# Two narrow attentions whose maxima and tiles follow a written-out order, with a butterfly feed-forward's weights multiplied out by GpSimd during the first of them

## The chip, the cores and the metric

The kernel runs on one core of a Trainium2 chip. The metric is the device time of one execution in microseconds (us), the median of several runs. The engines are named as in the profile: PE is TensorE's matmul (PEld its weight load), DVE is VectorE, ACT is ScalarE, POOL is GpSimd, and SP is SyncE, which here issues the DMAs. Every engine works through its own program in order. A wait on a semaphore holds everything behind it on that engine.

## The reference, cut to what matters

The reference is two layers of a small transformer over 2048 tokens of 128 features. Every step is `x = x + step(layernorm(x))`. Layer 0 has a narrow causal attention "a", a butterfly feed-forward, a narrow causal attention "b" and the same feed-forward once more. Layer 1 has a diagonal attention, a quantized feed-forward, a wide attention and the quantized feed-forward again; the change doesn't touch them.

```python
# attention a (b: the same with scores + lambda * (tanh(Q) J) tanh(K)); 16 heads, d = 8
qkv = x @ in_proj_w.T + in_proj_b
scores = einsum('bqhd,bkhd->bhqk', q, k) * d ** (-0.5)
scores = where(mask, -inf, scores)          # causal
attn = softmax(scores, axis=-1)
ctx = einsum('bhqk,bkhd->bqhd', attn, v)
return ctx @ out_proj_w.T + out_proj_b
...
# butterfly feed-forward, D_HIDDEN = 512, 9 factors up and 9 down
def butterfly(y, weights, dim):
    for stage in range(weights.shape[0]):
        s = 2 ** stage
        a, b = halves of y in pairs i, i + s
        na = w[..., 0, 0] * a + w[..., 0, 1] * b
        nb2 = w[..., 1, 0] * a + w[..., 1, 1] * b
        y = the two put back in their places
    return y
h = einsum('bsd,dh->bsh', x, W_exp) + b_exp
h = gelu(butterfly(h, up_weights, 512) + up_bias)
y = einsum('bsh,hd->bsd', butterfly(h, down_weights, 512), W_con) + b_con + down_bias
```

The butterflies are linear, so the kernel multiplies their factors into the two weight matrices once (`f_w` from `f_exp`, and `f_con`), and into the bias row `f_bexp`. Both uses of the feed-forward then run with two plain products.

## The kernel before, in words

`narrow_attention` (L269) runs once for each kind. It projects, cuts q and k into three bf16 parts each and stores the parts to DRAM (`q_parts`, `k_parts`). Then it goes through the 16 heads, and at the end it writes the attention's output (the block at L747).

In a head, the 2048 x 2048 causal scores are cut into 16 tiles `t` of 128 keys, and each tile's queries into pieces of up to 512: 40 pieces. For each piece PE makes a **score** (L538) into one of `SRING` = 3 banks, ACT takes its exponential into `pr` (L653), and POOL zeroes the upper triangle of the tile's diagonal square (`affine_select`, L522). When all pieces of a tile are there, PE **applies** the tile: up to four matmuls (L556), each into its own group of 32 columns, which sum the context and the denominator. `pr` holds `PRING` = 3 tiles. ACT copies the context out behind the first exponential of the next head (`take_context`, L645).

Each row's maximum has to be known before its scores, since it is subtracted inside the score's product. A head has `NM` = 17 **steps of maxima**: each makes two banks of unsubtracted scores with only the top parts, one on the upper 64 rows of the array (`qs`, `ks`) and one on the lower 64 (`qd`, `kd`) (L586; the causal mask of the diagonal steps at L578). DVE reduces them (L692), then brings the maxima together and cuts them into three bf16 parts (L696 to L707, "the cut"). PE turns these into rows (**the turn**, L594), ACT copies them (`take_turn`, L638), and SP moves them into the score's operands (`shift`). The 17 steps and the turn are 18 **slots**. Those for head h+1 are spread over the pieces of head h, and the first maxima step of head h+2 is issued `EARLY` = 6 slots ahead.

Three orders matter. On PE, per piece n of head h: the score of piece n + `AHEAD` (2), then as many slots as `pushed[n]` (even in the number of 128-squares done) asks for, then the tile if n was its last piece. On SP, per head: `keep` (the context's stores of the head before), `shift`, and, once the head's scores and maxima are through, `stage(h+3)`: ten DMAs that copy the parts into the operands, the full rows (`qs`, `ks`) before the top rows (`qd`, `kd`). On POOL, per head: sixteen affine selects, with the copies of the values (`values`, L512) behind the fifth.

`prepare_ffn` (L787 to L857) stands between attention "a" and the next layer norm. Its two tables (`bf_tu`, `bf_td`, each 9 factors of two rows of 512 for 128 partitions, 4608 KB) are loaded in the output block. DVE multiplies the up factors into `f_exp` and the bias row, POOL the down factors into `f_con` (two mults and an add a factor, L808 and the line behind it). Then PE turns the row (L846) and `f_con` (L851), and DVE copies both.

Of the kernel before, what the change touches and what calls it, by code (L numbers as in the profile page):

```python
# [268 lines left out]
def narrow_attention(k, w, dram, kind, tables=None):  # L269
# [17 lines left out]
    with ExitStack() as phase:  # L287
# [127 lines left out]
        pieces, maxima_steps = pieces_of_head(), maxima_of_head()  # L415
        NP, NM = len(pieces), len(maxima_steps)
        AHEAD, SRING, PRING, BUFS = 2, 3, 3, 3
# [21 lines left out]
        n_stage = 2 * (len(all_rows) + len(top_rows))  # L439
        staged = [k.sig(f"na_staged{b}") for b in range(BUFS)]  # L440
        scored, exped, applied, vstaged = k.sig("na_scored"), k.sig("na_exped"), k.sig("na_applied"), k.sig("na_vstaged")
# [5 lines left out]
        with ExitStack() as ctx:  # L447
# [12 lines left out]
            mt = k.sb("na_mt", [PARTS * TT, P], BF16, ctx=ctx)  # L460

            with nc.Block() as block:
                @block.sync
                def _(sp):
                    def stage(h):

                        b = h % BUFS
                        for to_q, to_k, first, some in ((qs, ks, 0, all_rows), (qd, kd, TOP, top_rows)):
                            for i, n, at in some:
                                r = slice(first + at, first + at + n * rows)  # L470
                                one = q_parts[i:i + 1, h, 0:rows, :]
                                sp.dma_start(to_q[r, b, :], one.broadcast_to([n, rows, S])).then_inc(staged[b].sem, 16)
                                sp.dma_start(to_k[r, b, :], k_parts[0:n, h, 0:rows, :]).then_inc(staged[b].sem, 16)
# [16 lines left out]

                    sp.wait_ge(cleared.sem, cleared.base + 4)
# [17 lines left out]
                def _(pool):  # L509
# [6 lines left out]
                    for h in range(2):  # L516
                        values(h)
                    for h in range(H):
                        for t in range(TT):
# [3 lines left out]
                                                    pattern=[[1, P]], channel_multiplier=-1).then_inc(masked.sem, 1)  # L523
                            if t == 4 and 1 <= h < H - 1:
# [4 lines left out]
                def _(pe):  # L529
# [31 lines left out]
                    def maxima(h, j):  # L561
# [13 lines left out]
                        two = maxima_steps[j]  # L575
# [39 lines left out]
                    for h in range(H):  # L615
                        done = 0
                        for n in range(NP):
# [5 lines left out]
                            while done < pushed[n]:  # L623
                                head, r = divmod(EARLY - 1 + done, NM + 1)
# [3 lines left out]
                            if n == last_piece[pieces[n][0]]:  # L628
                                apply(h, pieces[n][0])

                @block.scalar
                def _(act):
# [15 lines left out]
                    for h in range(H):  # L648
                        for n, (t, q, m) in enumerate(pieces):
# [7 lines left out]
                            if n == TURN_STEP + AHEAD and h + 1 < H:  # L657
# [58 lines left out]
            for b in range(BUFS):  # L716
                staged[b].passed(16 * n_stage * len(range(b, H, BUFS)))
            vstaged.passed(H)
# [14 lines left out]
            cleared.passed(4)  # L733


    loads = butterfly_tables(k, dram, tables) if tables else []
    with ExitStack() as ctx:
# [39 lines left out]
    return [table for table, _, _ in loads]  # L777
# [3 lines left out]
def butterfly_tables(k, dram, ctx):  # L781

    return [(k.sb(name, [P, STAGES, 2, FF], ctx=ctx), dram[src], k.sig(signal))
            for name, src, signal in (("bf_tu", "f_up", "bf_tabled"), ("bf_td", "f_down", "bf_down_tabled"))]


def prepare_ffn(k, w, tu, td):  # L787
# [3 lines left out]
    tabled, up, rowed, down = k.sig("bf_tabled"), k.sig("bf_up"), k.sig("bf_row"), k.sig("bf_down")  # L791
    down_tabled, turned, turn_out = k.sig("bf_down_tabled"), k.sig("bf_turned"), k.sig("bf_turn_out")
    with ExitStack() as ctx:
        yu = [k.sb(f"bf_yu{n}", [P, FF], ctx=ctx) for n in range(2)]
        yd = [k.sb(f"bf_yd{n}", [P, FF], ctx=ctx) for n in range(2)]
        yb = [k.sb(f"bf_yb{n}", [1, FF], ctx=ctx) for n in range(2)]
        half = {n: [k.sb(f"bf_{n}{i}", [rows, FF], ctx=ctx) for i in range(2)]
                for n, rows in (("hu", P), ("hd", P), ("hb", 1))}

        def stage(eng, sem, n, s, table, rows, src, parts, dst):  # L800

            size = 2 ** s
            pairs = src.rearrange("p (n i s) -> p n i s", i=2, s=size)
            if n:
                eng.wait_ge(sem.sem, sem.base + 3 * n)
            for i in range(2):
                spread = pairs[:, :, i:i + 1, :].broadcast_to([rows, FF // (2 * size), 2, size])
                eng.tensor_tensor(parts[i].rearrange("p (n i s) -> p n i s", i=2, s=size), spread,  # L808
                                  table[0:rows, s, i, :].rearrange("p (n i s) -> p n i s", i=2, s=size),
                                  ALU.mult).then_inc(sem.sem, 1)  # L810
            eng.wait_ge(sem.sem, sem.base + 3 * n + 2)
            eng.tensor_tensor(dst, parts[0], parts[1], ALU.add).then_inc(sem.sem, 1)

        with nc.Block() as block:
            @block.gpsimd
            def _(pool):
                pool.wait_ge(down_tabled.sem, down_tabled.base + 16)
                at = w["f_con"]
                for n, s in enumerate(reversed(range(STAGES))):
                    stage(nc.gpsimd, down, n, s, td, P, at[:, :], [h[:, :] for h in half["hd"]], yd[n % 2][:, :])  # L820
                    at = yd[n % 2]

            @block.vector
            def _(dve):
                dve.wait_ge(tabled.sem, tabled.base + 16)
                at, row = w["f_exp"], w["f_bexp"]
                for s in range(STAGES):
                    to = w["f_w"] if s == STAGES - 1 else yu[s % 2]
# [1161 lines left out]
```

## Time and profile before

| | |
|---|---|
| median of 3 runs | 3907.9 us (3907.22 to 3912.62) |
| the profiled execution | 3914.91 us, its span 3913.2 us |
| mean granted TensorE clock | 0.834 of full speed |
| busy in the span | PE 3275.3, DVE 2780.0, ACT 2138.6, POOL 1505.4 us |

The profiled execution is a run of its own, so it has its own time; the rows below are of it. Busy times are those of the whole span, over stages with different limits; what bounds a stage is to be read from that stage.

### The profile page before, as it was taken

The numbers are of one execution on the slowest core, as the hardware profiler recorded it, in microseconds if no ns is written. First come the engines' busy times: TensorE is split into PE (matmuls) and PEld (weight loads), VectorE is DVE, ScalarE is ACT, GpSimd is POOL, SyncE is SP. The second block draws the span as 40 slices with busy tenths as digits, with TensorE's granted clock in tenths as the row PEclk, the third lists the DMA queues.
The fourth block names the chain that finished last, engine by engine and source line by source line (L and its number), as shares of the span: only waits on it lengthen the run. The fifth ranks groups of instructions, "written<-read, shape, count | busy, mean of one in ns | idle before, by whom it ended". The sixth has DMA issues, their size and how long they took to land. (4 is left out here: it accounts for less than half of the span.)

```text
span 3913.2 us, 49445 instructions
## 1 busy us (share of the span) xinstructions
PE 3275.3 (84%) x15263; PEld 981.8 (25%) x15263; DVE 2780.0 (71%) x3745; ACT 2138.6 (55%) x3405; POOL 1505.4 (38%) x1327
## 2 busy tenths in 40 slices
PE   2899981559999668888886699999999999999996
PEld 1222220212222221111114233333333333333333
DVE  4777748467777349999996577776777777767675
ACT  1567660326666449999994144444444444444443
POOL 1111115201111100000002177777777777777772
PEclk7899985769999765555557599999999999999997
DMA  3111102211111021111200000000000000000000
GB/s 118 38 41 50 41 22 114 65 49 52 47 48 45 25 45 16 14 18 12 18 6 1 0 1 1 1 1 1 1 1 1 1 1 1 1 1 1 1 1 11
DMA packets 72314, 88.92 MB, mean 23 GB/s; under 512 B 47477, under 2 KB 57720, under 8 KB 70841
## 3 DMA queue, kind: packets, MB, share of 16 engines
q1 hardware_dynamic: 72088, 86.23, 8.7%
q8 instruction: 136, 2.23, 0.2%
q14 instruction: 58, 0.47, 0.0%
q0 software_dynamic: 32, 0.00, 0.0%
HBM read 67.97 MB, written 17.83 MB: 22 GB/s over the span
## 5 line engine op out<-in xcount | busy, mean ns | idle before, releaser
L1542 POOL TENSOR_TENSOR wi_acc<-wi_acc,wi_pr 128x1024 f32<-128x1024 f32 x448 | 1098.3, 2471 | 195.3 <-ACT wi_pr L1743 194.1
L1743 ACT ACTIVATE wi_pr<-ps,wi_undo 128x1024 f32<-128x1024 f32 x512 | 567.9, 1113 | 752.7 <-PE ps L1568 723.1
L1801 DVE TENSOR_REDUCE wi_pmax<-ps 128x1 f32<-128x512 f32 x1088 | 717.4, 687 | 251.1 <-PE ps L1602 244.5
L653 ACT ACTIVATE na_pr<-ps 128x512 f32<-128x512 f32 (+3 forms) x1280 | 612.8, 535 | 289.6 <-PE ps L538 286.2
L692 DVE TENSOR_REDUCE na_pmax<-ps 128x8 f32<-128x1024 f32 x480 | 580.9, 1220 | 220.5 <-PE ps L586 213.1
L1039 PE MATMUL ps<-di_qs,di_ks 72*128 72x512 bf16 x1024 | 529.0, 621 | 89.0 <-ACT ps L1067 27.7
L1050 DVE TENSOR_REDUCE di_m_head<-ps 128x1 f32<-128x1024 f32 x512 | 580.6, 1210 | 16.6 <-PE ps L1039 14.3
L1577 PE MATMUL ps<-wi_pr,wi_v 128*64 128x512 f32 x2048 | 567.1, 633 | 12.8 <-DVE wi_ou L1838 12.8
L1067 ACT ACTIVATE ps<-ps,di_m_head 128x1024 f32<-128x1024 f32 x512 | 557.1, 1088 | 27.1 <-DVE di_m_head L1050 27.1
L522 POOL TENSOR_SCALAR_AFFINE_SELECT na_pr<-na_pr 128x128 f32<-128x128 f32 x512 | 149.6, 292 | 888.0 <-ACT na_pr L653 883.2
L538 PE MATMUL ps<-na_qs,na_ks 75*128 75x512 bf16 (+7 forms) x1280 | 390.3, 362 | 21.5 <-ACT na_pr L653 11.4
L1602 PE MATMUL ps<-wi_kk,wi_qq 128*128 128x512 f16 x1088 | 375.5, 396 | 21.9 <-DVE wi_kk L1793 15.9
L556 PE MATMUL ps<-na_pr,na_vs 128*32 128x256 f32 (+3 forms) x3712 | 388.2, 436 | 2.2 <-ACT na_pr L653 1.0
L222 POOL TENSOR_TENSOR ln_rs<-ln_ve,nhalf 128x4 f32<-128x4 f32 x32 | 32.3, 1009 | 827.8 <-DVE ln_nm L216 827.0
L1565 PE MATMUL ps<-wi_qq,wi_kk 128*128 128x512 f16 x1028 | 320.5, 395 | 26.1 <-issue 16.1
L586 PE MATMUL ps<-na_ks,na_qs 64*128 64x512 bf16 (+2 forms) x832 | 221.7, 324 | 132.3 <-DMA na_kd<-k_parts 109.7
L1568 PE MATMUL ps<-wi_ql,wi_kh 66*128 66x512 f16 x1028 | 317.2, 390 | 0.0
L586 PE MATMUL ps<-na_kd,na_qd 64*128 64x512 bf16 (+2 forms) x832 | 221.8, 324 | 0.0
L1039 PEld LDWEIGHTS ps<-di_qs,di_ks 72*128 72x128 bf16 x1024 | 67.6, 110 | 549.6 <-ACT ps L1067 534.1
L538 PEld LDWEIGHTS ps<-na_qs,na_ks 75*128 75x128 bf16 (+1 forms) x1280 | 93.0, 97 | 374.0 <-ACT na_pr L653 292.5
L1602 PEld LDWEIGHTS ps<-wi_kk,wi_qq 128*128 128x128 f16 x1088 | 78.3, 97 | 404.9 <-DVE wi_pmax L1801 372.8
L1542 POOL TENSOR_TENSOR wi_acc<-wi_pr 128x1024 f32<-128x1024 f32 x32 | 75.1, 2347 | 253.0 <-ACT wi_pr L1743 253.0
(274 smaller groups left out, 2989.3 us busy)
## 6 DMA issues: line engine op xcount, KB each, us to landing
q_parts<-na_qp SPq DMA_DIRECT2D x9, 512.0 KB, 3.8
k_parts<-na_kp SPq DMA_DIRECT2D x9, 512.0 KB, 4.1
na_qs<-q_parts SPq DMA_DIRECT2D x48, 96.0 KB
na_ks<-k_parts SPq DMA_DIRECT2D x48, 96.0 KB
bf_tu<-f_up SPq DMA_DIRECT2D x1, 4608.0 KB, 17.8
bf_td<-f_down SPq DMA_DIRECT2D x1, 4608.0 KB, 28.2
di_qs<-dq_parts SPq DMA_DIRECT2D x144, 32.0 KB
di_ks<-dk_parts SPq DMA_DIRECT2D x144, 32.0 KB
```

The source lines that it names most:

```text
L538: mm = nc.tensor.matmul(out, ks[0:KROWS, h % BUFS, t * P:(t + 1) * P], qs[0:KROWS, h % BUFS, q:q + m], start=True, stop=True)
L586: mm = nc.tensor.matmul(ps[:, at + half, col:col + count * P], q_side[r, b, i * P:(i + 1) * P], k_side[r, b, first * P:(first + count) * P ...
L653: nc.scalar.activation(pr[:, (h * TT + t) % PRING, q:q + m], ps[:, (h * NP + n) % SRING, 0:m], ACT.Exp).then_inc(exped.sem, 1)
L692: nc.vector.tensor_reduce(to, ps[:, b:b + 2, :].rearrange("p a (n l) -> p (a n) l", l=P), AX.X, ALU.max).then_inc(max_out.sem, 1)
L1039: mm = nc.tensor.matmul(ps[:, HB * (n % SLOTS) + j, :], ks[0:rows, b, c * P:(c + 1) * P], qs[0:rows, b, chunk(HB * half + j)], start=True, ...
L1050: nc.vector.tensor_reduce(m_head[:, b, n:n + 1], ps[:, at:at + HB, :], AX.XY, ALU.min).then_inc(lowest.sem, 1)
L1067: nc.scalar.activation(piece, piece, ACT.Exp, bias=m_head[:, b, n:n + 1], scale=-1.0, accum_out=t_head[:, b, n:n + 1]).then_inc(exped.sem, 1)
L1542: nc.gpsimd.tensor_tensor(part, so_far, pr[:, n % RING, :], ALU.add).then_inc(summed.sem, 1 + (n == 3) * NH)
L1577: mm = nc.tensor.matmul(ps[g * HD:(g + 1) * HD, OUTB + half, :], vf[:, buf, t, :], lanes(pr[:, n % RING, :], g), start=(t == 0), stop=(t = ...
L1602: nc.tensor.matmul(out, qq[:, buf, i * P:(i + 1) * P], kk[:, buf, chunk(c)], start=True, stop=True).then_inc(given.sem, 1)
L1743: nc.scalar.activation(pr[:, n % RING, :], ps[:, slot(n):slot(n) + 2, :].rearrange("p a b -> p (a b)"), ACT.Exp, scale=undo[:, b:b + 1]).t ...
L1801: nc.vector.tensor_reduce(pmax[:, j:j + 1], take(e0 + j, first), AX.X, ALU.max).then_inc(took_v.sem, 1)
```

## The change

**A written order, for both kinds.** `pushed` goes. Two tables say behind which piece PE issues how many slots, and which tiles. At a piece the score comes first as before, then the tiles, then the slots; before, the slots stood ahead of the tile. `turn_after` is the piece of the turn, taken from the tables. `PRING` is 4. `stage` copies the top rows first, with semaphores of their own (`topped`), and the first maxima step of a head waits for both.

**The weave, in kind "a" only.** SP's `factors(s)` loads one up and one down factor (512 KB each) into one of two tables, behind the shift of heads 0 to 8. In heads 1 to 9 POOL issues one of nine `tensor_tensor` operations behind each of the first nine affine selects: three for `f_w`, three for `f_con`, three for the one-row `f_bexp`. `butterfly_tables` and `prepare_ffn` go; `finish_ffn` keeps PE's turns and DVE's copies.

```diff
-        AHEAD, SRING, PRING, BUFS = 2, 3, 3, 3
+        AHEAD, SRING, PRING, BUFS = 2, 3, 4, 3
...
-        blocks = [sum(m for _, _, m in pieces[:n + 1]) // P for n in range(NP)]
-        pushed = [(NM + 1) * b // blocks[-1] for b in blocks]
-        TURN_STEP = next(n for n in range(NP) if pushed[n] > NM + 1 - EARLY)
+        slots_after = {1: 1, 2: 1, 5: 2, 10: 2, 15: 2, 19: 2, 25: 1, 28: 1, 31: 1, 34: 2, 36: 2, 39: 1}
+        tiles_after = {4: (0,), 8: (1,), 12: (2,), 16: (3,), 22: (4, 5), 28: (6,), 31: (7, 8), 35: (9, 10, 11), 39: (12, 13, 14, 15)}
...
-                        for to_q, to_k, first, some in ((qs, ks, 0, all_rows), (qd, kd, TOP, top_rows)):
...
+                        for i, n, at in top_rows:
...
+                            sp.dma_start(kd[r, b, :], k_parts[0:n, h, 0:rows, :]).then_inc(topped[b].sem, 16)
+                        for i, n, at in all_rows:
...
+                    def factors(s):
...
+                        if s >= 2:
+                            sp.wait_ge(folded.sem, folded.base + 9 * (s - 1))
+                        for n, (name, at) in enumerate((("f_up", s), ("f_down", STAGES - 1 - s))):
+                            sp.dma_start(tables[s % 2][:, n, :, :], dram[name][at].partition_broadcast(P)
+                                         ).then_inc(tabled[s % 2].sem, 16)
...
+                        if woven and h < STAGES:
+                            factors(h)
...
+                    def fold(s):
...
+                        pool.wait_ge(tabled[s % 2].sem, tabled[s % 2].base + 32 * (s // 2 + 1))
...
+                        folding = fold(h - 1) if woven and 1 <= h <= STAGES else iter(())
...
+                            next(folding, None)
...
+                            pe.wait_ge(topped[b].sem, topped[b].base + 16 * n_top * (h // BUFS + 1))
...
-                            while done < pushed[n]:
-                                head, r = divmod(EARLY - 1 + done, NM + 1)
+                            for t in tiles_after.get(n, ()):
+                                apply(h, t)
+                            for _ in range(slots_after.get(n, 0)):
+                                head, r = divmod(done, NM + 1)
...
-                            if n == last_piece[pieces[n][0]]:
-                                apply(h, pieces[n][0])
...
-                for table, rows, tabled in loads:
-                    sp.dma_start(table[:, :, :, :], rows.partition_broadcast(P)).then_inc(tabled.sem, 16)
...
+def weave_stage(nc, pool, n, s, table, parts, src, dst, rows, sem):
...
+    for i in range(2):
+        pool.wait_ge(sem.sem, sem.base + 3 * n + (i if i else 0))
...
+        nc.gpsimd.tensor_tensor(parts[i][0:rows, :].rearrange("p (n i s) -> p n i s", i=2, s=size), spread,
+                                table[0:rows, i, :].rearrange("p (n i s) -> p n i s", i=2, s=size), ALU.mult
+                                ).then_inc(sem.sem, 1)
+        yield
+    pool.wait_ge(sem.sem, sem.base + 3 * n + 2)
+    nc.gpsimd.tensor_tensor(dst, parts[0][0:rows, :], parts[1][0:rows, :], ALU.add).then_inc(sem.sem, 1)
+    yield
...
-            prepare_ffn(k, w, *narrow_attention(k, w, dram, "a", tables))
+        narrow_attention(k, w, dram, "a")
+        finish_ffn(k, w)
```

In the changed kernel the lines are: score L575, tile L593, mask L616, maxima L624, turn L632, affine select L558, mult L827 and add L832 of the weave, values L535.

How the instructions move on PE around the turn, in the second head of attention "a", before (score L538, tile L556, maxima L586, turn L594; ps is PSUM, `na_pr` the exponentials, `na_mparts` the cut maxima):

```order
L538 MATMUL ps<-na_qs,na_ks 128x512 x2
L586 MATMUL ps<-na_ks,na_qs 128x512
L586 MATMUL ps<-na_kd,na_qd 128x512
L556 MATMUL ps<-na_pr,na_vs 32x256 x2
L556 MATMUL ps<-na_pr,na_vs 32x384 x2
L538 MATMUL ps<-na_qs,na_ks 128x128
L538 MATMUL ps<-na_qs,na_ks 128x512
L594 MATMUL ps<-identb,na_mparts 48x128
L538 MATMUL ps<-na_qs,na_ks 128x512
L556 MATMUL ps<-na_pr,na_vs 32x256 x3
L556 MATMUL ps<-na_pr,na_vs 32x384
```

And in the changed kernel at the same turn:

```order
L575 MATMUL ps<-na_qs,na_ks 128x512 x3
L593 MATMUL ps<-na_pr,na_vs 32x256 x2
L593 MATMUL ps<-na_pr,na_vs 32x384 x2
L624 MATMUL ps<-na_ks,na_qs 128x512
L624 MATMUL ps<-na_kd,na_qd 128x512
L575 MATMUL ps<-na_qs,na_ks 128x384
L575 MATMUL ps<-na_qs,na_ks 128x512
L575 MATMUL ps<-na_qs,na_ks 128x256
L593 MATMUL ps<-na_pr,na_vs 32x256 x3
L593 MATMUL ps<-na_pr,na_vs 32x384
L593 MATMUL ps<-na_pr,na_vs 32x256 x4
L632 MATMUL ps<-identb,na_mparts 48x128
```

The pair of maxima ahead of the turn (the last two lines of L586, the last two of L624) has three scores and seven tiles' matmuls more between itself and the turn, where before it had one tile and two scores.

PE at the end of the same head, whose last pieces have 256 and 128 queries; the 512s behind them are the next head's first. Before:

```order
L538 MATMUL ps<-na_qs,na_ks 128x256
L586 MATMUL ps<-na_ks,na_qs 128x512
L586 MATMUL ps<-na_kd,na_qd 128x512
L556 MATMUL ps<-na_pr,na_vs 32x128 x4
L538 MATMUL ps<-na_qs,na_ks 128x128
L556 MATMUL ps<-na_pr,na_vs 32x128 x3
L538 MATMUL ps<-na_qs,na_ks 128x512
L556 MATMUL ps<-na_pr,na_vs 32x128 x2
L538 MATMUL ps<-na_qs,na_ks 128x512
L586 MATMUL ps<-na_ks,na_qs 128x512
L586 MATMUL ps<-na_kd,na_qd 128x512
L556 MATMUL ps<-na_pr,na_vs 32x128
```

And in the changed kernel:

```order
L575 MATMUL ps<-na_qs,na_ks 128x256
L624 MATMUL ps<-na_ks,na_qs 128x512
L624 MATMUL ps<-na_kd,na_qd 128x512
L624 MATMUL ps<-na_ks,na_qs 128x512
L624 MATMUL ps<-na_kd,na_qd 128x512
L575 MATMUL ps<-na_qs,na_ks 128x128
L575 MATMUL ps<-na_qs,na_ks 128x512 x2
L593 MATMUL ps<-na_pr,na_vs 32x128 x10
L624 MATMUL ps<-na_ks,na_qs 128x512
L624 MATMUL ps<-na_kd,na_qd 128x512
L575 MATMUL ps<-na_qs,na_ks 128x512 x2
L624 MATMUL ps<-na_ks,na_qs 128x512
```

The last four tiles, before one by one between scores and maxima, now stand in one run (x10) behind the next head's second score.

POOL in the first two heads of attention "a" (`na_vtok` and `na_vs` are the values), before:

```order
L514 MEMSET na_vs 128x32x16
L515 MEMSET na_vs 128x32x8
L512 COPY na_vs<-na_vtok 128x16x8 x2
L522 AFFINE_SELECT na_pr<-na_pr 128x128 x21
L512 COPY na_vs<-na_vtok 128x16x8
L522 AFFINE_SELECT na_pr<-na_pr 128x128 x16
L512 COPY na_vs<-na_vtok 128x16x8
```

And in the changed kernel (`bf_table` holds the factors, `bf_half` the two products):

```order
L558 AFFINE_SELECT na_pr<-na_pr 128x128 x17
L827 TENSOR_TENSOR bf_half_75<-f_exp,bf_table_73 128x512
L558 AFFINE_SELECT na_pr<-na_pr 128x128
L827 TENSOR_TENSOR bf_half_76<-f_exp,bf_table_73 128x512
L558 AFFINE_SELECT na_pr<-na_pr 128x128
L832 TENSOR_TENSOR f_w<-bf_half_75,bf_half_76 128x512
L558 AFFINE_SELECT na_pr<-na_pr 128x128
L827 TENSOR_TENSOR bf_half_75<-f_con,bf_table_73 128x512
L558 AFFINE_SELECT na_pr<-na_pr 128x128
L827 TENSOR_TENSOR bf_half_76<-f_con,bf_table_73 128x512
L535 COPY na_vs<-na_vtok 128x16x8
L558 AFFINE_SELECT na_pr<-na_pr 128x128
```

Behind each of the second head's first affine selects now stands one operation of 128 x 512.

## Rows read from the trace of the kernel before

**Rows 1.** Windows of both attentions: length, PE, PEld, DVE, ACT, POOL, clock, DMA, GB/s.
```profile
235.50:264.08 28.58, 27.79 (x215) 7.72 (x213) 22.11 (x29) 19.93 (x44) 4.92 (x17) 1.00 0.14 45
930.00:960.00 30.00, 28.10 (x208) 7.50 (x207) 21.57 (x28) 19.11 (x42) 4.62 (x16) 0.94 0.18 49
```

**Rows 2.** Timeline of ACT: context copies, one per head, of heads 13, 0 and 13.
```profile
520.77 0.60 ACT L645 ACTIVATE na_us<-ps 128x512 f32<-128x512 f32 x1 [0.72 <-PE ps L556]
872.17 0.60 ACT L645 ACTIVATE na_us<-ps 128x512 f32<-128x512 f32 x1 [0.73 <-PE ps L556]
1259.23 0.60 ACT L645 ACTIVATE na_us<-ps 128x512 f32<-128x512 f32 x1 [0.73 <-PE ps L556]
```

**Rows 3.** Timeline of DVE and PE between the first attention and the layer norm.
```profile
612.00 1.29 DVE L808 TENSOR_TENSOR bf_hu<-f_exp,bf_tu 128x512 f32<-128x512 f32 x2 [0.30 <-PEq L742]
673.80 1.86 PE L846 MATMUL ps<-ones,bf_yb 1*128 1x1 f32 x8 [62.90 <-DVE bf_yb L812]
677.41 3.30 PE L161 MATMUL ps<-ident,XT 128*128 128x128 f32 x16 [0.70 <-PEq L814]
```

**Rows 4.** Timeline of PE in one head: start, length, engine, line, operation, shape, count.
```profile
237.21 1.06 PE L556 MATMUL ps<-na_pr,na_vs 128*32 128x512 f32 x8
238.21 0.55 PE L538 MATMUL ps<-na_qs,na_ks 75*128 75x512 bf16 x2
...
262.43 0.39 PE L538 MATMUL ps<-na_qs,na_ks 75*128 75x512 bf16 x1
262.76 0.39 PE L586 MATMUL ps<-na_ks,na_qs 64*128 64x512 bf16 x1
263.07 0.41 PE L556 MATMUL ps<-na_pr,na_vs 128*32 128x128 f32 x2
263.41 0.60 PE L538 MATMUL ps<-na_qs,na_ks 75*128 75x512 bf16 x2
263.95 0.39 PE L586 MATMUL ps<-na_kd,na_qd 64*128 64x512 bf16 x1
```

**Rows 5.** The same timeline: what PE waited for, with the idle time in brackets.
```profile
236.07 0.88 PE L538 MATMUL ps<-na_qs,na_ks 75*128 75x512 bf16 x2 [0.32 <-ACT na_pr L653]
...
254.07 0.24 PE L594 MATMUL ps<-identb,na_mparts 128*48 128x128 bf16 x1 [0.37 <-DVE na_mparts L707]
```

**Rows 6.** Timeline of ACT in the same head: exponentials and the context copy.
```profile
235.43 2.55 ACT L653 ACTIVATE na_pr<-ps 128x512 f32<-128x512 f32 x5
238.63 1.96 ACT L653 ACTIVATE na_pr<-ps 128x512 f32<-128x512 f32 x4 [0.65 <-PE ps L538]
...
263.52 0.60 ACT L645 ACTIVATE na_us<-ps 128x512 f32<-128x512 f32 x1 [0.73 <-PE ps L556]
```

**Rows 7.** Timeline of DVE: reduces of the maxima, at the start and in the head.
```profile
92.03 6.87 DVE L692 TENSOR_REDUCE na_pmax<-ps 128x8 f32<-128x1024 f32 x6
...
251.72 1.23 DVE L692 TENSOR_REDUCE na_tmax<-ps 128x8 f32<-128x1024 f32 x1 [0.86 <-PE ps L586]
...
263.19 1.22 DVE L692 TENSOR_REDUCE na_pmax<-ps 128x8 f32<-128x1024 f32 x1 [0.95 <-PE ps L586]
```

**Rows 8.** Second attention: SP's first staging transfer of two heads, PE's wait between.
```profile
870.17 0.75 SPq L472 DMA_DIRECT2D na_qs<-q_parts  x1
...
890.41 0.39 PE L586 MATMUL ps<-na_ks,na_qs 64*128 64x512 bf16 x1 [0.96 <-DMA na_kd<-k_parts]
...
899.34 0.76 SPq L472 DMA_DIRECT2D na_qs<-q_parts  x1
```

**Rows 9.** One line's durations (min/median/max), then the page's group of late reduces.
```profile
L808 POOL TENSOR_TENSOR bf_hd<-bf_yd,bf_td x16: 1482/1701/2908, 618.6 to 662.2; 128x512 f32<-128x512 f32 x16
L808 DVE TENSOR_TENSOR bf_hb<-bf_yb,bf_tu x16: 672/1737/1771, 621.9 to 672.4; 1x512 f32<-1x512 f32 x16
...
L1801 DVE TENSOR_REDUCE wi_pmax<-ps 128x1 f32<-128x512 f32 x1088 | 717.4, 687 | 251.1 <-PE ps L1602 244.5
```

**Rows 10.** DMA issues on the page: KB each, us to landing.
```profile
bf_td<-f_down SPq DMA_DIRECT2D x1, 4608.0 KB, 28.2
```

More of the change, by code:

```diff
@@ L266, in split_parts, with narrow_attention @@
     eng.tensor_tensor(parts[2], rest, parts[1], ALU.subtract).then_inc(sem, 1)
-def narrow_attention(k, w, dram, kind, tables=None):
+def narrow_attention(k, w, dram, kind):
     nc, ps, XT, XN = k.nc, k.ps, w["XT"], w["XN"]
@@ L460, in narrow_attention @@
             mt = k.sb("na_mt", [PARTS * TT, P], BF16, ctx=ctx)
+            woven = kind == "a"
+            if woven:
+                tables = [k.sb(f"bf_table{b}", [P, 2, 2, FF], ctx=ctx) for b in range(2)]
+                half = [k.sb(f"bf_half{i}", [P, FF], ctx=ctx) for i in range(2)]
+                tabled = [k.sig(f"bf_tabled{b}") for b in range(2)]
+                folded = k.sig("bf_folded")
             with nc.Block() as block:
@@ L733, in narrow_attention @@
             cleared.passed(4)
-    loads = butterfly_tables(k, dram, tables) if tables else []
+            if woven:
+                for b in range(2):
+                    tabled[b].passed(32 * len(range(b, STAGES, 2)))
+                folded.passed(9 * STAGES)
     with ExitStack() as ctx:
@@ L776, in narrow_attention @@
             s.passed(CH)
[L777 to L787, printed above, removed]
-    nc, ps = k.nc, k.ps
[L791 to L828, printed above, removed]
-                    stage(nc.vector, up, s, s, tu, P, at[:, :], [h[:, :] for h in half["hu"]], to[:, :])
-                    stage(nc.vector, rowed, s, s, tu, 1, row[0:1, :], [h[0:1, :] for h in half["hb"]], yb[s % 2][0:1, :])
-                    at, row = to, yb[s % 2]
-                first = COLS.index("f_up0")
-                dve.wait_ge(turned.sem, turned.base + 1)
-                nc.vector.tensor_tensor(w["f_b"][:, :], ps[:, 0, 0:FT], w["cols"][:, first:first + FT], ALU.add)
-                for f in range(FT):
-                    dve.wait_ge(turned.sem, turned.base + 2 + f)
-                    nc.vector.tensor_copy(w["f_wd"][:, f, :], ps[:, 1 + f, 0:P])
-                nc.vector.tensor_tensor(w["f_bo"][:, :], w["col"]("f_bcon"), w["col"]("f_bdown"), ALU.add)
-            @block.tensor
-            def _(pe):
-                pe.wait_ge(rowed.sem, rowed.base + 3 * STAGES)
-                row = yb[(STAGES - 1) % 2]
-                for f in range(FT):
-                    mm = nc.tensor.matmul(ps[:, 0, f:f + 1], row[0:1, f * P:(f + 1) * P], w["ones"][0:1, 0:1],
-                                          start=True, stop=True)
-                mm.then_inc(turned.sem, 1)
-                pe.wait_ge(down.sem, down.base + 3 * STAGES)
-                for f in range(FT):
-                    nc.tensor.transpose(ps[:, 1 + f, 0:P], yd[(STAGES - 1) % 2][:, f * P:(f + 1) * P],
-                                        w["ident"][:, :]).then_inc(turned.sem, 1)
-    tabled.passed(16)
-    down_tabled.passed(16)
-    for s in (up, rowed, down):
-        s.passed(3 * STAGES)
@@ new lines, in finish_ffn, with _ @@
+def finish_ffn(k, w):
+    nc, ps = k.nc, k.ps
+    turned = k.sig("bf_turned")
+    with nc.Block() as block:
+        @block.tensor
+        def _(pe):
+            for f in range(FT):
+                mm = nc.tensor.matmul(ps[:, 0, f:f + 1], w["f_bexp"][0:1, f * P:(f + 1) * P], w["ones"][0:1, 0:1],
+                                      start=True, stop=True)
+            mm.then_inc(turned.sem, 1)
+            for f in range(FT):
+                nc.tensor.transpose(ps[:, 1 + f, 0:P], w["f_con"][:, f * P:(f + 1) * P], w["ident"][:, :]
+                                    ).then_inc(turned.sem, 1)
+        @block.vector
+        def _(dve):
+            first = COLS.index("f_up0")
+            dve.wait_ge(turned.sem, turned.base + 1)
+            nc.vector.tensor_tensor(w["f_b"][:, :], ps[:, 0, 0:FT], w["cols"][:, first:first + FT], ALU.add)
+            for f in range(FT):
+                dve.wait_ge(turned.sem, turned.base + 2 + f)
+                nc.vector.tensor_copy(w["f_wd"][:, f, :], ps[:, 1 + f, 0:P])
+            nc.vector.tensor_tensor(w["f_bo"][:, :], w["col"]("f_bcon"), w["col"]("f_bdown"), ALU.add)
@@ L1905, in program @@
         weights_loaded(k)
-        with ExitStack() as tables:
-            prepare_ffn(k, w, *narrow_attention(k, w, dram, "a", tables))
+        narrow_attention(k, w, dram, "a")
+        finish_ffn(k, w)
         layernorm(k, w, XT, XN)
```

38 lines of the change are left out of this document (27 added, 11 removed).

## The prediction

> **What bounds the kernel now.** I read the busy time by windows first, then the start of the context copies (one per head), the timeline of PE, DVE and ACT in one steady head, the timeline between the first attention and the layer norm behind it, and SP's queue in the second attention.
>
> In a steady head of the first attention PE is busy 27.79 of 28.58 us at the full clock (2.4 GHz), DVE 22.11, ACT 19.93 and POOL only 4.92 [rows 1]. So PE sets the pace there. The copies confirm it: from 263.52 [rows 6] to 520.77 [rows 2] are nine heads of 28.58 us. In the second attention 872.17 to 1259.23 [rows 2] are thirteen heads of 29.77 us, with some stretches at a granted clock of 0.94 [rows 1]. Between the attention and the next layer norm PE does nothing: it waits 62.90 us for DVE's last factor of the row [rows 3].
>
> **What PE's time in a head is made of.** The program streams three kinds of matmul: scores (rows of the full array, the mask and the turn with them), maxima (two halves of 64 rows side by side), and tiles (four groups of 32 columns side by side). One score of 512 columns takes 0.33 us until the maxima matmul behind it starts (262.43 to 262.76). Two scores in a run take 0.54 (263.41 to 263.95). So a further score costs 0.21 to 0.22, and 0.10 of the 0.33 is the change of kind. Maxima to tile is the same: 0.31 (262.76 to 263.07). A tile with 512 columns in each group takes 1.00 with its change of kind (237.21 to 238.21), one with 128 takes 0.34 (263.07 to 263.41); between them I count 0.22 more for every 128 columns [rows 4].
>
> The Trainium skill, "TensorEngine Tiling", section Tiling Modes, says that a change of tiling mode drains the engine. "TensorE: Matmul & The Clock Gate", section Single matmul latency, puts the fixed part of a lone matmul at about 166 ns with the clock up; taken as the price of a change it would make, by estimate, 3.0 us of the 18 changes below instead of 1.8. The rows say 0.10 a change, so the row decides.
>
> **The uneven order.** I counted changes of kind in the two programs' order from one turn to the next: 57 per head before, 39 now. The matmuls and their columns are the same. Tiles stand in nine groups instead of sixteen, and maxima in twelve instead of seventeen. That is 18 x 0.10 = 1.8 us per head off PE's own time.
>
> The waits change too. Before, PE waits three times in a head. The first pair of scores waits for the exponentials behind the context copy: 0.32 idle ahead of it, and the pair lasts 0.88 where a free pair lasts 0.60. The turn waits 0.37 for DVE's cut of the maxima [rows 4, 5]. With the start-up that the idle column hides, these are 1.1 us. I walked the new order with running sums of these prices.
> - Head's start: the context copy follows the last tile by about 0.04 and holds ACT for a step of 0.5; exponentials of 512 step by 0.48 (five in 2.55), start 0.42 after their score (238.21 to 238.63) and last 0.60 [rows 4, 6]. Score 4 must wait for exponential 1, which stands behind the copy. That leaves about 0.2 us of wait.
> - The turn: DVE finishes its cut 1.1 us after the last reduce of the head's maxima (252.95 to the turn at 254.07, which waited for it) [rows 5, 7]. In the new order the last maxima are issued at piece 25 and the turn at piece 31, with a pass of tiles 6, 7 and 8 between. PE gets there some 1.3 us after DVE, so this wait goes.
> - Pairs of maxima: a reduce starts 0.43 after its matmul (262.76 to 263.19) and reduces in a row step by 1.13 (six in 6.87) [rows 4, 7]. From the first of the pair after piece 34 to the second of the pair after piece 36 PE has 2.78 us of other work; DVE is done with the second reduce after 0.43 + 1.13 + 0.09 + 1.22 = 2.87. A wait of 0.1 us, and another 0.1 at piece 2. The later pairs stand 2.7 us and more apart, above two steps of DVE.
>
> So 0.45 us of waits instead of 1.1, which makes the head 28.58 - 1.8 - 0.65 = 26.1 us (bounds: 25.7 with no wait, 27.3 if each pair waited as the first of rows 5 did). DVE's 22.11 still fits inside. The gain is 2.5 us in thirteen heads (32), and some 4 us more over head 0 and the last two, which have fewer slots: 36 us.
>
> **The weave, heads 1 to 9.** Nine TENSOR_TENSOR a head go onto POOL, one behind each of its first nine affine selects. They lasted 1.48 to 2.91 us beside DVE (median 1.70) [rows 9]; nine make 15 us, on top of 4.92, so POOL is at 20 of 26 us and no bound. What is queued behind each is the next tile's affine select, for which PE's tiles wait. First pieces of the early tiles are three or four exponentials apart, and every tile is now applied at least one piece after its last one, so I find no late mask. The cost I see is on DVE: the short operations with two SBUF inputs in the cut. A DVE operation of one row took 0.67 alone and 1.74 beside POOL [rows 9]. Two such stand in the cut; in the walk one of them meets the ninth operation, and DVE's queue behind it (the first reduces of the head after next) is up to 1.5 us late, of which PE sees perhaps 0.3. The large reduces read PSUM; the 1088 reduces of 512 columns late in the program kept to 687 ns beside a POOL that works without pause there [rows 9], so I cost them at nothing; if they were held, each would lose up to 1 us.
>
> The tables come in two transfers of 512 KB per head, behind the shift and ahead of the next staging. 2 x 4608 KB landed in 28.2 us [rows 10], so one MB takes about 3.1 us, most of it before staging starts. What may be late next is the staging of head h+3, needed by the first maxima after piece 28. Before, it lands in time in the first attention; I take 0.2 us a head. Weave and tables together: 9 x 0.5 = 5 us lost (bounds 0 and 20). First attention: -31 us.
>
> **The second attention** is paced by staging. SP starts it at 870.17 and PE's first maxima of that head wait until 890.41, 0.96 idle: 20.24 us. From there to the next staging start (899.34) it is 8.93 [rows 8]; the sum is the head, 29.17. The transfers are the same ten a head, only in another order, so I keep 20.24. The rest changes: the first maxima now stand after piece 28, and from there to the head's last score are three scores, tiles 7 and 8, the turn, three scores, a pair, a score, tiles 9 to 11, a score, a pair, a score. By the prices of rows 4 that is 6.1 us, with the 0.1 of wait and 0.25 to SP's start 6.45. The head is 20.24 + 6.45 = 26.7, just above PE's own 26.1; the remaining wait of some 0.6 is shorter than those after which the clock fell, so I expect no lost clock either. (29.77 - 26.7) x 13 = 40, and 4 for the other three heads: -44 us (bounds: 20 and 54).
>
> **The preparation.** DVE's first factor stands at 612.00, PE's first matmul of the block at 673.80, the next layer norm at 677.41 [rows 3]. The new block keeps PE's two steps and DVE's copies, 3.6 us, and can start them at 612.0: -61.8 us. Nothing takes its place, since POOL's 81 operations end in head 9 and the block comes after head 15.
>
> **Sum.** 62 + 31 + 44 = 137 off the profiled execution's 3914.9 makes 3778. That execution lies 7.0 above the median of the runs (3907.9) and 2.3 above their highest, so for the median I subtract the same from 3907.9 and round the gain down to 133, as the walks leave out small waits: **3775 us**.
>
> **Rivals.**
> - *The port holds DVE (chance 0.15).* If both two-input operations of the cut, and copies too, wait out a POOL operation, DVE is 3 us late in each woven head and PE sees 2 of them: 9 x 2 = 18 us more, 3793. For it: 1.74 against 0.67. Against it: POOL is idle half of the stretch in which the cut stands. The Trainium skill, "SBUF — State Buffer", section Who interferes with whom, says that a VectorE operation with two SBUF inputs and a GpSimd operation that reads SBUF exclude each other for a whole instruction, and that a reduce never contends; the 0.67 and 1.74 agree with the first.
> - *Staging paces both attentions (0.17).* If the tables push the first attention's staging past its slack (some 2 us) by 1.5, and the second's takes 21 instead of 20.24, nine heads lose 1.5 and sixteen 0.8: 26 us more, 3801; with pairs of maxima waiting 0.5 more as well, 3815.
> - *PE runs free (0.15).* No waits in the first attention and staging hidden in the second: 25.7 and 26.1, 10 and 10 us less: 3755.
> - *The order gains nothing (0.05).* If the 0.10 is no change of kind but work that moves along, only the preparation is saved: 3846.
> - *The clock falls (0.03, slower).* If the longer groups of tiles leave gaps after which PE is granted 1.2 GHz, a whole head at that clock takes some 20 us more. From seven such heads of 32 on the gain is gone; ten give 3975. The 0.94 windows of the second attention speak for it; against it, it stood at 1.00 where waits were under 0.7.
>
> My forecast has 0.45, with its own range 3762 to 3788. The range 3752 to 3815 leaves out the last two and tails. A measurement of this kernel can tell about 0.2% (8 us) from no change: faster 0.95, same 0.02, slower 0.03.
>
> **What would show it.** Context copies 26.1 us apart in late heads of the first attention (10 to 13) and about 0.5 more in heads 1 to 9; 26.7 in the second, with a short wait on the staging ahead of one maxima matmul per head; PE's wait ahead of the block after the attention gone, with 3.6 us from its first matmul to the layer norm; POOL near 20 us a head in heads 1 to 9. Wrong if copies are 27 us or more apart in heads without a weave (then the price of a change or the walk fails), if woven heads are over 1 us longer than unwoven ones, or if clock 0.5 shows inside an attention.

## The result, and the profile after

The changed kernel takes 3784.4 us (median, 3780.9 to 3787.3) against 3908.7 before: a ratio of 0.968, interval 0.9663 to 0.9697. The forecast was 3775, its range 3752 to 3815. The profiled execution took 3784.01 us, its span 3782.3; before these were 3914.91 and 3913.2. Divided at the context copies, the two spans differ like this (us):

| stretch | before | after | gain | forecast |
|---|---|---|---|---|
| start to the first attention's first copy, and on to its last | 149.2 + 427.1 | 145.7 + 390.0 | 3.5 + 37.1 | 31 |
| to the second attention's first copy | 295.9 | 231.8 | 64.1 | 62 |
| to its last copy | 437.8 | 410.2 | 27.7 | 44 |
| to the end | 2603.2 | 2604.8 | -1.5 | 0 |

So the sum hides two errors of opposite sign: the first attention gained 10 more than forecast, the second 16 less. That the time came within 10 us of the forecast is in part luck. (The profiled execution of before lies 6 us above its median, so the gains of the table add to 131 where the medians differ by 124.)

The busy time by windows of the changed kernel (length, PE, PEld, DVE, ACT, POOL, granted clock, DMA share, GB/s): a woven head and an unwoven one of the first attention, then two heads of the second. They answer to [rows 1].

```profile
303.67:329.83 26.16, 25.57 (x214) 8.63 (x213) 22.71 (x29) 19.60 (x43) 15.77 (x26) 1.00 0.26 87
434.88:460.83 25.95, 25.50 (x214) 8.63 (x213) 21.51 (x28) 19.60 (x43) 4.92 (x17) 1.00 0.14 48
850.68:877.91 27.23, 25.58 (x214) 8.64 (x213) 21.78 (x29) 19.62 (x44) 4.92 (x17) 1.00 0.19 55
906.82:936.19 29.37, 27.11 (x214) 9.05 (x213) 21.98 (x29) 19.66 (x44) 4.92 (x17) 0.94 0.17 50
```

In a steady head of the first attention PE is busy in all but 0.45 to 0.59 us. In the second it is idle for 1.65 in the one head shown; in the other the granted clock, a mean of its two levels (2.4 and 1.2 GHz), falls to 0.94 behind a wait of 1.76. The timeline of ACT gives the mean: thirteen heads of 27.87 us, where [rows 2] gave 29.77.

```profile
767.39 0.60 ACT L683 ACTIVATE na_us<-ps 128x512 f32<-128x512 f32 x1
1129.70 0.60 ACT L683 ACTIVATE na_us<-ps 128x512 f32<-128x512 f32 x1
```

The timeline of PE behind the first attention, which answers to [rows 3]: the block starts as soon as the output is through and the layer norm follows 3.57 us after it.

```profile
571.38 1.83 PE L845 MATMUL ps<-ones,f_bexp 1*128 1x1 f32 x8 [1.09 <-PEq L784]
...
574.95 3.64 PE L161 MATMUL ps<-ident,XT 128*128 128x128 f32 x16 [0.70 <-PEq L841]
```

DVE and POOL in the woven head above, from the two engines' timelines: DVE's reduce of SBUF (L721) runs inside an operation of the weave, the first operation of the cut (L738) starts inside the ninth and ends with it.

```profile
317.18 0.16 DVE L721 TENSOR_REDUCE na_tmax<-na_pmax 128x4 f32<-128x8 f32 x1
...
321.72 1.18 DVE L738 TENSOR_SCALAR na_mparts<-na_rmax 128x16 bf16<-128x16 f32 x1
```
```profile
316.15 1.27 POOL L832 TENSOR_TENSOR f_con<-bf_half,bf_half 128x512 f32<-128x512 f32 x1
...
321.61 1.25 POOL L832 TENSOR_TENSOR f_bexp<-bf_half,bf_half 1x512 f32<-1x512 f32 x1
```

And the staging of the second attention, which answers to [rows 8]: SP's first transfer of two heads, and between them PE's first maxima step.

```profile
794.41 0.76 SPq L479 DMA_DIRECT2D na_qd<-q_parts  x1
...
821.65 0.76 SPq L479 DMA_DIRECT2D na_qd<-q_parts  x1
```
```profile
815.13 0.39 PE L624 MATMUL ps<-na_ks,na_qs 64*128 64x512 bf16 x1 [1.22 <-DMA na_ks<-k_parts]
```

From staging's start to PE is 20.72 us here, from there to the next start 6.52.

### The profile page after: what moved, and what is told of

Its sections match the earlier page's. It is cut to its first block and busy times, and to the rows that moved or that the text cites. A ratio compares the mean times of both kernels' runs of the same rounds, so it can differ in the third digit from the quotient of the medians.

```text
span 3782.3 us, 49438 instructions
## 1 busy us (share of the span) xinstructions
PE 3203.7 (85%) x15231; PEld 1014.0 (27%) x15263; DVE 2715.9 (72%) x3691; ACT 2129.9 (56%) x3405; POOL 1554.3 (41%) x1381
## 5 line engine op out<-in xcount | busy, mean ns | idle before, releaser
L691 ACT ACTIVATE na_pr<-ps 128x512 f32<-128x512 f32 (+3 forms) x1280 | 602.7, 538 | 231.7 <-PE ps L575 184.9
L730 DVE TENSOR_REDUCE na_pmax<-ps 128x8 f32<-128x1024 f32 x480 | 568.2, 1219 | 136.2 <-PE ps L624 130.3
L1043 PE MATMUL ps<-di_qs,di_ks 72*128 72x512 bf16 x1024 | 529.0, 621 | 90.0 <-ACT ps L1071 27.8
L558 POOL TENSOR_SCALAR_AFFINE_SELECT na_pr<-na_pr 128x128 f32<-128x128 f32 x512 | 149.5, 292 | 701.3 <-ACT na_pr L691 701.2
L575 PE MATMUL ps<-na_qs,na_ks 75*128 75x512 bf16 (+7 forms) x1280 | 342.2, 356 | 15.6 <-DMA na_qs<-na_mt 9.7
L593 PE MATMUL ps<-na_pr,na_vs 128*32 128x256 f32 (+3 forms) x3712 | 339.6, 428 | 0.6 <-POOL na_pr L558 0.6
L624 PE MATMUL ps<-na_ks,na_qs 64*128 64x512 bf16 (+2 forms) x832 | 205.9, 324 | 144.6 <-DMA na_ks<-k_parts 113.9
L624 PE MATMUL ps<-na_kd,na_qd 64*128 64x512 bf16 (+2 forms) x832 | 205.9, 324 | 0.0
L575 PEld LDWEIGHTS ps<-na_qs,na_ks 75*128 75x128 bf16 (+1 forms) x1280 | 94.0, 97 | 288.7 <-ACT na_pr L691 218.9
```

The costliest lines, as they stand in the source:

```text
L575: mm = nc.tensor.matmul(out, ks[0:KROWS, h % BUFS, t * P:(t + 1) * P], qs[0:KROWS, h % BUFS, q:q + m], start=True, stop=True)
L624: mm = nc.tensor.matmul(ps[:, at + half, col:col + count * P], q_side[r, b, i * P:(i + 1) * P], k_side[r, b, first * P:(first + count) * P ...
L691: nc.scalar.activation(pr[:, (h * TT + t) % PRING, q:q + m], ps[:, (h * NP + n) % SRING, 0:m], ACT.Exp).then_inc(exped.sem, 1)
L730: nc.vector.tensor_reduce(to, ps[:, b:b + 2, :].rearrange("p a (n l) -> p (a n) l", l=P), AX.X, ALU.max).then_inc(max_out.sem, 1)
L1043: mm = nc.tensor.matmul(ps[:, HB * (n % SLOTS) + j, :], ks[0:rows, b, c * P:(c + 1) * P], qs[0:rows, b, chunk(HB * half + j)], start=True, ...
```

## The experiments

**Order and weave apart.** The changed kernel without the weave:

```diff
-            woven = kind == "a"
+            woven = False
...
-        narrow_attention(k, w, dram, "a")
-        finish_ffn(k, w)
+        with ExitStack() as made:
+            prepare_ffn(k, w, *narrow_attention(k, w, dram, "a", made))
```

> The changed kernel's order, staging and fourth tile buffer, with the preparation back behind the first attention and no weave. If the three parts add up, as I think: every steady head of the first attention takes 25.95 us (the changed kernel's heads without a weave), the way from the first attention's last context copy to the second's first is 64 us longer again, and the time is about 3784 + 64 - 2 = 3846 us. Rival: the weave costs the first attention nothing or the tables delay its staging; then heads 1 to 9 stay at 26.17 here or fall below 25.95. The second attention should be the same 27.9 us a head as in the changed kernel, since nothing of the weave is in it.

Measured 3840.3 us, ratio 0.9817 (0.9793 to 0.9841). Eleven of the heads 1 to 13 of the first attention take 25.94 to 25.97 us; two are longer (26.47 and 27.26, the latter by a wait of 1.1 for the shift). The way between the attentions is 294.5, 62.8 longer. The second attention came to 27.3 a head, not to the 27.9 that I expected: no clock was lost there, although PE waited up to 1.76 us for the staging.

The kernel before with the weave:

```diff
+                        if woven and h < STAGES:
+                            factors(h)
...
+                        folding = fold(h - 1) if woven and 1 <= h <= STAGES else iter(())
...
+                            next(folding, None)
```

> The kernel before with only the weave: even order, three tile buffers, full rows staged first. Expected: the 64 us of the preparation go, heads 10 to 13 of the first attention stay at 28.58 us, and heads 1 to 9 get 0.2 to 0.9 longer, because there a tile is applied right behind its last piece and its affine select can stand behind a 1.26 us operation; time 3847 to 3853 us, second attention unchanged at 29.8 a head. Rival: the weave is free in any order; then heads 1 to 9 stay at 28.58 and the time is 3845. Second rival: the even order has no room for it, heads over 1.5 us longer, 3858 or more.

Measured 3877.6 us, ratio 0.991 (0.9891 to 0.9928), some 25 above the end of what I expected. Unwoven heads stay at 28.58, woven ones take 31.7 on average. The two ratios multiply to 0.973 where both changes together give 0.968, so each is worth more with the other. The timelines of DVE, POOL and PE in the first woven head, and its window, show why:

```profile
166.62 1.04 DVE L731 TENSOR_SCALAR na_mparts<-na_rmax 128x16 bf16<-128x16 f32 x1
...
168.16 1.20 DVE L738 TENSOR_TENSOR na_mparts<-na_mrest,na_mparts 128x16 bf16<-128x16 f32 x1
```
```profile
166.37 1.26 POOL L821 TENSOR_TENSOR bf_half<-f_bexp,bf_table 1x512 f32<-1x512 f32 x1
...
168.07 1.25 POOL L826 TENSOR_TENSOR f_bexp<-bf_half,bf_half 1x512 f32<-1x512 f32 x1
```
```profile
169.41 0.24 PE L625 MATMUL ps<-identb,na_mparts 128*48 128x128 bf16 x1 [2.31 <-DVE na_mparts L738]
```
```profile
148.34:181.79 33.45, 30.72 (x214) 7.92 (x214) 25.08 (x29) 19.94 (x42) 16.07 (x27) 0.90 0.20 69
```

Two operations of the cut are held by two of the weave: each starts inside one and ends with it. PE stands before the turn, which waits for the cut, for 2.31 us, and the granted clock of the head falls to 0.90. This is my rival of the port, and it is here the whole difference: set against an unwoven head of the same run, PE falls behind by 1.94 us at the turn and by 2.93 at the lower clock behind it, and nowhere else. In the written order three scores and two tiles (eight matmuls) stand between the pair of maxima ahead of the turn and the turn, where the even order has two scores and one tile (four), and the turn does not wait. To test it, the last two operations were moved out of the cut:

```diff
-                            next(folding, None)
+                            if t < 7 or t in (12, 14):
+                                next(folding, None)
```

> The kernel before with the weave (even order, three tile buffers), with the eighth and ninth operation behind the thirteenth and fifteenth affine select instead of the eighth and ninth. In the run with the weave alone the eighth and ninth held two operations of DVE's cut for 1.04 and 1.20 us, PE's turn waited 2.3 us and the clock fell after it; woven heads took 29.3 to 34.6 us. If that overlap is the whole loss of the even order, woven heads take 28.6 to 28.9 us now, with no clock lost. Rival: the affine selects that stand behind the operations, or the tables, cost the most; then woven heads stay above 29.3.

Measured 3859.5 us in one run. Woven heads take 29.53, the clock stays at 1.00 and the cut's operations at 0.17. So 2.2 of the 3.1 us a head are gone. The other 0.9 is new, and mine: the summary of PE's waits in one head shows that the moved operations now delay the masks of short tiles (the turn's 0.4 is there in unwoven heads too).

```profile
PE ps L588 <- POOL na_pr L552: 0.8, 1, 0.8
PE ps L626 <- DVE na_mparts L739: 0.4, 1, 0.4
```

The same in the changed kernel, with one operation moved:

```diff
-                            next(folding, None)
+                            if t < 8 or t == 12:
+                                next(folding, None)
```

> The changed kernel with the weave's ninth operation of a head behind the thirteenth affine select instead of the ninth, so that no operation of GpSimd's weave lies in DVE's cut of the maxima. If the 0.22 us that a woven head is longer (26.17 against 25.95) come from the one cut operation of 1.18 us instead of 0.175, that operation is 0.175 again, PE's pair of maxima behind piece 36 starts 0.21 earlier, and steady woven heads take 25.95. Rival: the tables' transfers or the masks cost it; then they stay at 26.17.

Measured 3782.4 us in one run, no different in the whole; but four woven heads in a row take 25.95 to 25.98, and the cut's operation is never longer than 177 ns. The other five take 26.3 to 27.8; in two of them PE waits 0.7 and 0.9 us for the staging, and why was not tried. Set against an unwoven head, PE's instructions in a woven head of the changed kernel fall behind at one place only, by 0.21 us, at the first maxima step behind piece 34, which waits for the reduce that stands behind the cut. That is the weave's cost in a steady head.

**What a change of kind costs.** Tiles one by one again, and in another kernel slots spread evenly again:

```diff
-        tiles_after = {4: (0,), 8: (1,), 12: (2,), ...
+        tiles_after = {last_piece[t]: (t,) for t in range(TT)}
```
```diff
-        slots_after = {1: 1, 2: 1, 5: 2, 10: 2, ...
+        pushed = [(NM + 1) * b // blocks[-1] for b in blocks]
+        slots_after = {n: pushed[n] - (pushed[n - 1] if n else 0) for n in range(NP) if pushed[n] > (pushed[n - 1] if n else 0)}
```

> The changed kernel with each tile applied behind its own last piece again (sixteen places instead of nine), the slots as in the changed kernel. PE's order then has 52 changes of kind a head instead of 39. If a change costs 0.10 us whatever else happens, steady unwoven heads of the first attention go from 25.95 to 27.25 us or a little more (new waits come on top, PE busy about 26.8). Rival: the new order gains by the waits that it removes, not by the changes; then PE's busy time stays near 25.5 and the head moves by its waits alone.

> The changed kernel with the slots spread evenly again and the tiles in their nine groups: 48 changes of kind a head instead of 39. By 0.10 a change PE's busy time goes from 25.5 to 26.4 us in unwoven heads of the first attention and the head from 25.95 to 26.85 or more (the turn's wait may come back on top). Rival as for the tiles: PE's busy time stays at 25.5.

Measured 3852.7 and 3910.2 us in one run each. The windows of an unwoven head of the first attention in the two:

```profile
495.81:524.86 29.05, 27.55 (x215) 7.57 (x213) 21.75 (x28) 19.89 (x42) 4.92 (x17) 1.00 0.14 44
```
```profile
505.83:533.89 28.06, 26.96 (x215) 8.79 (x213) 21.91 (x28) 19.72 (x43) 4.99 (x17) 1.00 0.14 45
```

With 39, 48, 52 and 57 changes PE is busy 25.50, 26.96, 27.55 and 27.79 us: 0.13 a change from end to end (2.29 over 18). The steps are uneven (0.16, 0.15 and 0.05 a change), and the profile counts the start-up behind a wait as busy ([rows 5]: a pair of scores of 0.88 where a free one lasts 0.60), so 0.13 is rather an upper figure. The rival that only waits go is out. But neither half of the order keeps half of the gain: the heads, 28.06 and 29.05, are well above what I had expected, since waits come back with either (the turn's 1.0 with even slots; 0.7 for DVE's reduces and 0.7 for exponentials with single tiles). With even slots the weave also meets the cut again: woven heads take 33.1 on average.

**The fourth tile.**

```diff
-        AHEAD, SRING, PRING, BUFS = 2, 3, 4, 3
+        AHEAD, SRING, PRING, BUFS = 2, 3, 3, 3
```

> The changed kernel with three tiles of exponentials instead of four. If the groups of tiles need the fourth (the last group applies four tiles behind the next head's second score), ACT cannot write the last tile's exponentials until PE has applied the first of that group, PE waits for it in every head of both attentions, and a steady unwoven head of the first attention is 1 to 2 us longer than 25.95, the time 3810 to 3840. Rival: three are enough, since PE reaches the group late; then the heads stay at 25.95.

Measured 3805.9 us in one run. The head is 26.93, 0.98 longer, at the lower edge of what I expected, the time just below it; most woven heads are the same. What PE waits for most are masks, which are late because ACT had to wait for a free tile (PE's waits from 350 to 500 us):

```profile
PE ps L593 <- POOL na_pr L558: 2.4, 5, 0.5
```

**What paces the second attention.** Four staging buffers there, and in another kernel a transfer for each part:

```diff
-        AHEAD, SRING, PRING, BUFS = 2, 3, 4, 3
+        AHEAD, SRING, PRING, BUFS = 2, 3, 4, 3 if kind == "a" else 4
```
```diff
+                                for c0, cn in ([(0, n)] if kind == "a" else [(c, 1) for c in range(n)]):
...
+                                    sp.dma_start(to_q[r, b, :], one.broadcast_to([cn, rows, S])).then_inc(sem[b].sem, 16)
+                                    sp.dma_start(to_k[r, b, :], k_parts[c0:c0 + cn, h, 0:rows, :]).then_inc(sem[b].sem, 16)
```

> The changed kernel with four staging buffers instead of three in the second attention, so that staging may start one head earlier; transfers and order as they are. If staging's 21 us from its start to PE's first maxima step are what paces the second attention (as the forecast has it), the wait goes, its heads become 25.95 us like those of the first attention's heads without a weave, no clock falls there, and the time is about 3757 us. Rival: something else holds the second attention's heads (the mean of 27.9 holds three heads with a lower clock); then they keep over 27.

> The changed kernel with the second attention's staging cut into one transfer per part (20 transfers of 16 rows a head in place of ten of 16 to 48 rows). In the second attention the DMA share is 0.19 of 16 engines through the whole head, about three engines' worth, and a transfer's outer dimension is one to three parts. If only as many DMA engines work as there are parts in a transfer, transfers of 16 rows spread over all 16 and staging takes some 12 us (SP's 20 issues at 0.45 to 0.75 each, and 2 to land) instead of 21; then nothing waits for it, the second attention's heads go from 27.9 to 25.95 us as in the first, no clock is lost, and the time falls by 13 x 1.9 = 25 us and 2 more from the short heads, to about 3757. Rival: the transfers of a queue are worked off one after another at a latency each; then twice as many take as long or longer, and the heads stay at 27.9 or get slower.

With four buffers the heads come down to 25.95 (mean 26.21), as expected, and yet the time is 3783.3 us and not 3757 (ratio 0.9666, 0.9649 to 0.9682). Of the 21.6 us that the heads gain, 19.0 are lost again ahead of the first one: the first score's shift is queued on SP behind a fourth head's staging (PE's waits from 740 to 1180 us):

```profile
PE ps L575 <- DMA na_qs<-na_mt: 23.8, 3, 21.9
```

With split transfers the heads come to the same 26.21, and the time to 3749.9 us, ratio 0.9584 (0.9568 to 0.96): the fastest kernel here. By their landings in the trace, staging's 20 transfers are through 12.5 us after its start on average (11.7 to 13.0), the changed kernel's ten after 21.0, and the first fill is 12.7 us shorter too. The summary of DMA over one head's staging (packets, MB, share of 16 engines), in the changed kernel and with split transfers:

```profile
q1 hardware_dynamic: 720, 1.44, 22.8%
```
```profile
q1 hardware_dynamic: 689, 1.33, 60.1%
```

Much the same data kept 3.6 of 16 engines busy before and 9.6 now. The Trainium skill, "DMA: Bandwidth & Descriptors", section Rules for kernel authors, says that a transfer's slowest dimension sets how many of the 16 engines it uses, and that a leading broadcast of a few copies confines it to as many. The two shares agree: six of the ten old transfers lead with two or three parts, all of the new ones with 16 rows.

At last, the old order of the transfers:

```diff
-                        for i, n, at in top_rows:
...
-                        for i, n, at in all_rows:
+                        for i, n, at in all_rows:
...
+                        for i, n, at in top_rows:
```

> The changed kernel with the staging of both attentions in the order of before (full rows first, then top rows); the first maxima step still waits for both. In the profiles of the three kernels with full rows first the second attention takes 20.4 to 20.6 us on average from the start of staging to PE's first maxima step behind it, in the four with top rows first 20.9 to 21.1, one of which has heads of 30.9 us. If the order of the transfers makes that difference, the mean here is 20.5 again, the second attention's heads are about 27.3 and the time is some 6 us lower, 3778. Rival: the denser heads make it; then it stays at 21 and the time at 3784.

Measured 3777.6 us, ratio 0.9661 (0.9643 to 0.9678). The interval overlaps the changed kernel's, so the time alone does not settle it; besides, the changed kernel's profile lost 4.3 us to the clock in the second attention, and this one none. In the profile staging takes 20.66 us on average over thirteen heads, to PE's first maxima step, where the changed kernel has 21.02, and the heads 27.28. To the last landing it takes 20.25 to 20.56 in the four kernels with full rows first and 20.68 to 21.09 in the seven with top rows first and ten transfers a head. This speaks for the order; why it costs 0.4 us was not tried.

## Why the prediction was right or wrong, step by step

- **PE's own time: right, a little small.** Forecast -1.8 us a head at 0.10 a change; PE's busy time fell by 2.29 (0.13 a change). Some 0.3 of that is start-up behind waits, which the forecast had counted with the waits of before (1.1 us for 0.79 of idle time).
- **Waits in an unwoven head: right.** Forecast 0.45; idle 0.45, and a head of 25.95 instead of 26.1. What I left out is the shift behind the later turn: in some heads the next head's first score waits for it. The timeline of PE:

```profile
433.24 0.59 PE L575 MATMUL ps<-na_qs,na_ks 75*128 75x512 bf16 x2 [0.65 <-DMA na_qs<-na_mt]
```
- **The weave: mechanism right, size smaller.** I forecast one held operation of the cut, up to 1.5 us for DVE and 0.3 for PE; it was 1.0 (1.18 against 0.175) and 0.21. The operation is not one of the two with two inputs, as I had it, but the one-input tensor_scalar. Staging and tables cost 0.5 us in all instead of 0.2 a head, and POOL was busy 16 us, not 20, as nine operations took 11 (1.14 to 1.29 each). That it is cheap is owed to the order: in the even one it cost 28 us.
- **First attention's ends: too small.** Forecast 4 us for head 0 and the last two; from the start to the first copy it is 3.5, and the last two heads went from 27.39 + 28.12 to 26.25 + 22.61. In the last head of before the granted clock was 0.76; 4.8 us of its 28.12 are that (the second attention's last head, without it, took 23.36).
- **The preparation: right.** Forecast 61.8; DVE's first factor to the layer norm was 65.41, now PE's first turn to the layer norm 3.57: 61.84. The other 2.3 are in the second attention's first fill.
- **The second attention: wrong by 16 of 44 us.** The failed step is "the transfers are the same ten a head, only in another order, so I keep 20.24", with "I expect no lost clock either". First, 20.24 is one head; the mean of thirteen was 20.51 (3.5 us over thirteen heads). Second, staging now takes 21.02 (some 7 us). Third, PE's part, 6.52, agrees with my 6.45, but in three heads the clock fell behind waits of 1.72 to 1.94 us and it became 7.7 to 8.1 (4.3 us), which I had excluded because I had put the wait at 0.6. The length of a wait does not decide this alone: in the same attention the clock stayed at 1.00 behind waits of 2.24 and 2.45 us, and no run here shows what does. By the forecast's own sign (heads without a weave 27 us or more apart) it was wrong here, though neither the price of a change nor the walk of PE failed but the staging's time. That staging sets the pace was right: take the wait away, and the heads are 25.95.
- **The rival of staging (3801)** came half true: in the second attention, not in the first. **PE runs free** (3755) was not true of either: the first attention kept 0.45 us of waits a head, and 6 of its 10 us more came from its ends.

## What to carry to other kernels

Grouping matmuls of one kind shortens PE's own work, but the waits decide whether a head keeps it: two halves of this order, taken alone, gained little or nothing. Work put on GpSimd was cheap here only where little of it lay beside the short VectorE operations that another engine waits for; moving the consumer later did as much here as moving the work. When one transfer paces a stage, take its duration from all its occurrences, and look at how many DMA engines it uses before adding buffers.

## What the runs showed of the hardware that I had not expected

One-input operations on SBUF are held by GpSimd too: tensor_scalar 1.05 to 1.19 us instead of 0.174 (128 x 16), a copy of 128 x 4 1.29 instead of 0.172, while a reduce inside a weave operation kept its 0.16. The Trainium skill, "SBUF — State Buffer", section Who interferes with whom, names `copy` and `tensor_scalar` among the operations that can take the shared port pair, and says that a reduce never contends on trn2; the rows agree with both. The clock did not follow the length of the wait: it fell behind three waits of 1.72 to 1.94 us, and not behind two of 2.24 and 2.45 in the same attention.
